# A transformer block on 8 cores: an early table load, a value remainder in two parts, and projections between the last scores and sums

**Trace summary.** One profiled execution on the slowest core, in us unless ns is written; L12 is line 12 of the kernel. 1 busy time (PEld: TensorE's weight loads), 2 busy tenths in 40 slices (PEclk: granted clock), 3 DMA queues, 4 the chain that ended last, 5 costly groups with the idle time before them and its releaser, 6 DMA issues.

```text
span 104.0 us, 2552 instructions; the slowest of 8 cores (103.1 to 104.0 us)
## 1 busy us (share of the span) xinstructions
PE 92.7 (89%) x985; PEld 71.5 (69%) x985; DVE 78.3 (75%) x169; ACT 64.7 (62%) x108; POOL 50.8 (49%) x60
## 2 busy tenths in 40 slices
PE   4996987997999999999999995999999998999910
PEld 1364435556787898887978974999657457899700
DVE  1556989769789898998989969662488835955862
ACT  0029965889699899878898894993129017463200
POOL 4160399183937959869498792000100222532520
PEclk9999999999999999999999999999999999999965
DMA  0978399979992000000000000000000000000001
GB/s 30 250 178 277 66 402 345 265 218 411 422 407 87 3 0 6 0 0 0 6 0 0 9 0 0 6 0 6 0 0 0 0 0 0 3 6 0 0 6 50
DMA packets 3637, 9.01 MB, mean 87 GB/s; under 512 B 670, under 2 KB 2216, under 8 KB 3624
## 3 DMA queue, kind: packets, MB, share of 16 engines
q1 hardware_dynamic: 3024, 8.65, 25.2%
q10 hardware_dynamic: 600, 0.17, 0.7%
HBM read 5.81 MB, written 0.13 MB: 57 GB/s over the span
## 4 chain that ended last, share of the span: by engine, by line
PE 72%; DVE 12%; issue 6%; ACT 5%; POOL 1%; POOLq 1%; DVEq 0%; ACTq 0%
PE ps L360 11%; PE ps L264 10%; PE ps L430 5%; PE ps L530 5%; PE ps L327 5%; PE ps L387 4%; PE ps L426 4%; PE ps L410 4%; PE ps L389 4%; PE ps L390 4%; DVE negp L867 3%; PE ps L353 3%; DVE p L1036 2%; PE ps L303 2%; PE ps L400 2%
## 5 line engine op out<-in xcount | busy, mean ns | idle before, releaser
L781 POOL TENSOR_TENSOR plo<-p,phi 128x512 f16<-128x512 f32 x26 | 29.7, 1163 | 11.2 <-ACT phi L628 11.2
L867 DVE TENSOR_REDUCE negp<-ps 128x2 f32<-128x1024 f32 x16 | 19.5, 1224 | 4.2 <-PE ps L327 3.5
L619 ACT ACTIVATE p<-ps 128x512 f32<-128x512 f32 x32 | 17.3, 594 | 6.5 <-PE ps L360 4.1
L628 ACT ACTIVATE phi<-p 128x1024 f16<-128x1024 f32 (+1 forms) x17 | 17.1, 1010 | 0.8
L360 PE MATMUL ps<-q,k 64*128 64x256 f32 x192 | 15.3, 281 | 0.8 <-ACT p L619 0.8
L360 PEld LDWEIGHTS ps<-q,k 64*128 64x128 f32 x192 | 14.3, 186 | 1.5 <-ACT p L619 1.0
L387 PE MATMUL ps<-val,phi 128*128 128x65 f16 x128 | 13.2, 193 | 0.7 <-issue 0.7
L389 PE MATMUL ps<-val,phi 128*128 128x64 f16 x128 | 13.1, 194 | 0.0
L390 PE MATMUL ps<-val,plo 128*128 128x65 f16 x128 | 13.1, 192 | 0.0
L387 PEld LDWEIGHTS ps<-val,phi 128*128 128x128 f16 x128 | 11.7, 96 | 1.8 <-issue 1.1
L389 PEld LDWEIGHTS ps<-val,phi 128*128 128x128 f16 x128 | 11.8, 97 | 0.1
(11 more groups left out here) (156 smaller groups left out, 209.7 us busy)
## 6 DMA issues: line engine op xcount, KB each, us to landing
wf<-in_wf SPq DMA_DIRECT2D x3, 768.0 KB, 6.0
wfr<-wf SPq DMA_DIRECT2D x3, 768.0 KB, 12.3
wv<-in_wv SPq DMA_DIRECT2D x1, 512.0 KB, 6.5
wf<-in_wf SPq DMA_DIRECT2D x1, 512.0 KB, 10.1
wo<-in_wo SPq DMA_DIRECT2D x1, 512.0 KB, 11.3
wfr<-wf SPq DMA_DIRECT2D x1, 512.0 KB, 11.1
wqk<-in_wk SPq DMA_DIRECT2D x2, 192.0 KB, 7.1
wqk<-in_wq SPq DMA_DIRECT2D x2, 192.0 KB, 7.1
```

Of the source, the lines that this page charges most:

```text
L619: act.activation(p32[:, c, h, :], ps[:, st_bank("s", n), :], ACT.Exp, scale=1.0 / ROOT)\
L628: act.activation(phi[j % 2][:, c, h, :], p32[:, c, h, :], ACT.Copy).then_inc(s["phi_made"], 1)
L781: pool.tensor_tensor(plo[j % 2][:, c, h, :], p32[:, c, h, :], phi[j % 2][:, c, h, :], ALU.subtract)\
L867: dve.tensor_reduce(negp[:].rearrange("p (h w) -> p h w", h=2)[:, :, t], ps[:, bank:bank + 2, :], AX, ALU.max, negate=True).then_inc(s["ma ...
```

**Timings so far.**

| | before |
|---|---|
| time, median of 3 runs | 106.66 us |
| the profiled execution: its own time / its span (slowest core) | 105.98 / 104.0 us |
| spans of the 8 cores | 103.1 to 104.0 us |
| granted TensorE clock, mean of each core | 0.978 to 0.992 |
| busy: TensorE, VectorE, ScalarE, GpSimd | 92.7, 78.3, 64.7, 50.8 us |
| chain that ended last: TensorE, VectorE, issue, ScalarE | 72%, 12%, 6%, 5% |

**Task.**

```python
# x: (4, 512, 128); 16 heads of 64
def attn_ref(x, ...):
    q = heads(_ln(x, lnq_s, lnq_b) @ Wq + bq)      # k, v alike, each with a norm of its own
    scores = einsum('bhqd,bhkd->bhqk', q, k) / sqrt(128)
    p = softmax(scores + mask)                     # triu(k=S-1): one masked element per head
    att = einsum('bhqk,bhkd->bhqd', p, v)
    h = att @ Wo + bo + x
    y = _ln(h, lnm_s, lnm_b)
    return gelu(y @ W1 + b1) @ W2 + b2 + h
def ffn_ref(x, ...):
    h = silu((x @ w1.T) * w1_s) * ((x @ w2.T) * w2_s)
    h = gelu((h @ h1.T) * h1_s); h = gelu((h @ h2.T) * h2_s)
    return (h @ w3.T) * w3_s
x = x + _layernorm(attn_ref(_layernorm(x)))
x = x + _layernorm(ffn_ref(_layernorm(x)))
```

**Modification.** On ScalarE a small Identity activation is placed ahead of the first waits. The fourth value tile's (n = 3) rounded part and remainder, both on VectorE, are separated: the remainder now comes in step 1, between the two maxima of pair 2, and the first weighted sum waits for three remainders in place of four. In step 0 the turn of pair 1's maxima comes ahead of pair 2's keys. At the end, pair 1 is projected after the turns of step 6, pair 2 between the two halves of pair 7's scores, pair 3 between the two sums of pair 7, pair 4 after the turn of pair 6, pair 5 after the turn of pair 7, ahead of the residual; the two sums of pair 6 follow each other.

```diff
-V_NEEDED = ((4, 4), (6, 8))
+V_NEEDED = ((3, 4), (6, 8))
...
-PROJECTED = {6: (0,), 7: (1, 2, 3, 4), 8: (5,)}
+PROJECTED = {6: ((0,), (1,)), 7: ((2,), ()), 8: ((3,), (4,))}
...
                     if is_pair(i + 1) and is_pair(i + 2):
                         score_maxima(i + 1, 1)
+                    if i == LAST:
+                        project(PROJECTED[i][0])
                     if is_pair(i):
                         shifted(i, 1)
                     if i == LAST - 1:
                         score_maxima(LAST, 1)
                         values(i - 1, 1)
-                        project(PROJECTED[i])
+                        project(PROJECTED[i][0])
                     if i == 0:
                         value_tile(2)
+                        turn_maxima(1)
                         keys(2)
-                        turn_maxima(1)
                         value_tile(3)
...
                     if i == PAIRS:
+                        project(PROJECTED[i][0])
                         values(i - 1, 1)
-                        project(PROJECTED[i])
                     if is_pair(i - 2):
                         turn_att(i - 2)
                     if i == LAST:
                         values(i - 1, 0)
-                        project(PROJECTED[i])
+                    if i == LAST - 1 or i == PAIRS:
+                        project(PROJECTED[i][1])
                     if is_pair(i - 1) and i not in (LAST - 1, PAIRS):
                         values(i - 1, 1)
+                turn_att(PAIRS - 1)
+                project((PAIRS - 3,))
                 pe.wait_ge(s["xb_made"], 1)
                 for t in range(QT):
                     pe.matmul(ps[:, KB, tile(t)], ident[:], xb[:, t, :], ...)
-                turn_att(PAIRS - 1)
                 project((PAIRS - 2, PAIRS - 1)).then_inc(s["h_out"], 1)
...
+                act.wait_ge(s["half_set"], 1)
+                act.activation(warm[:], half[:], ACT.Identity)
                 act.wait_ge(s["vec_in"], 16)
                 act.wait_ge(s["z_turned"], 1)
                 act.activation(zq[:], ps[:, ZT_Q, 0:OWN_TOKENS], ACT.Identity, ...)
...
+                def values_hi(n):
+                    dve.wait_ge(s["v_out"], n + 1)
+                    t, part = V_TILES[n]
+                    dve.tensor_scalar(val[:, t, part * 8:part * 8 + 8, 0:HD],
+                                      ps[:, st_bank("v", n), :].rearrange("p (g w) -> p g w", w=HD),
+                                      v_scales[:, 0:1], None, ALU.mult).then_inc(s["v_hi_dve"], 1)
+
                 def values_lo(n):
...
                     if n == 3:
-                        dve.wait_ge(s["v_out"], n + 1)
-                        dve.tensor_scalar(at[:, :, 0:HD], ..., v_scales[:, 0:1], None, ALU.mult).then_inc(s["v_hi_dve"], 1)
                         dve.wait_ge(s["v_hi_dve"], 1)
...
                     if is_pair(i + 1):
                         maxima(i + 1, 0)
+                    if i == 1:
+                        values_lo(3)
                     if is_pair(i + 1) and i:
                         queries_lo(i + 1)
...
                     if i == 0:
                         values_lo(2)
                         keys_lo(2)
-                        values_lo(3)
+                        values_hi(3)
```

More of the change, by code:

```diff
@@ L898, in values_lo @@
                     if n == 3:
-                        dve.wait_ge(s["v_out"], n + 1)
-                        dve.tensor_scalar(at[:, :, 0:HD], ps[:, st_bank("v", n), :].rearrange("p (g w) -> p g w", w=HD),
-                                          v_scales[:, 0:1], None, ALU.mult).then_inc(s["v_hi_dve"], 1)
                         dve.wait_ge(s["v_hi_dve"], 1)
```

**Estimate beforehand.** The prediction took a chain that changes engine, ScalarE and VectorE at the head, TensorE through the middle, softmax waits at the end. Head 0.6, values 0.6 and tail 0.8 sum to 2.0 us: 106.66 to about 104.6 us, range 103.9 to 105.7.

**Outcome.** New time over old: 0.9846, so faster.

The changed kernel took 105.33 us (median of 22 runs) where the kernel before took 106.69 us (22 runs). The ratio is 0.9846, 95% interval 0.9823 to 0.9868, which is 1.6 us less. It leaves out executions over 1.5% longer than the fastest of their kernel: 8 of 22 of the changed kernel, each with one or two cores at a granted clock of 0.956 to 0.971, and 3 of 22 of the kernel before, a difference whose cause is not known. The profiled execution took 104.32 us; its slowest core has a span of 102.4 us (104.0 before), the eight cores 101.2 to 102.4 us.

A forecast was written before the change was run, and what follows sets the result against it.

The forecast's parts named there:

- the tail: After the last scores, 62.30 to 64.85 us: two projections fill TensorE's waits, about 0.95 us, some given back; counted 0.8 us.
- the value part: Ahead of the first weighted sum: TensorE's 0.7 us wait for the fourth value remainder should go; counted 0.6 us.
- the head: Between first transposes and zq: early table load leaves the path, 1.28 us, but VectorE becomes the limit sooner; counted 0.6 us.
- What is saved ahead of that stretch should arrive at its end: Middle, a third of the span to 62 us: TensorE is busy nine tenths or more, so earlier savings pass through.

**Why the prediction came out near, and the step of it that missed.**

**The measured outcome and its main cause.** The changed kernel took 0.9846 of the time (0.9823 to 0.9868), 1.6 us less. The main cause is the tail, the work between the last scores and the norm of h: with only the projections, the sums of pair 6 and the last turn put back in their old places the kernel took 0.9960 (0.9925 to 0.9995) of the time before. Between half and three quarters of the gain hang on them. The half is by the mean core, which is the span averaged over the eight cores, beside the kernel before on the same chip: it gained 2.08 us with the whole change and 1.00 us without this part. The three quarters are by the two ratios. From the shift of pair 7 to the norm of h the mean of the cores fell from 11.80 to 10.80 us. The other causes are seen in their stretches only: 0.63 us for the value part, from the first maxima to the shift of pair 2, and 0.35 us at the head in the profile compared. Against these, 0.32 us were lost in step 2, from the shift of pair 2 to that of pair 3. With the table load alone put back the ratio was 0.9857 (0.9781 to 0.9932), with the value part alone undone 0.9865 (0.9777 to 0.9952). So by the time neither of the two is shown to be worth anything by itself.

**The head (forecast 0.6 us): right in its mechanism.** The prediction took the table load of 1.28 us off the path but let VectorE's own work cap the gain. VectorE did become the limit: its way from the first normalised tile (zk) to the first maxima fell from 4.60 to 3.84 us on the slowest core, 0.76 us, not 1.28. The mean gain in this profile was only 0.35 us from the first statistics. On some cores the first weights came later than the early query part (zq) could use them: TensorE waited up to 0.6 us for them. In the other four profiles with the early load the stretch took 8.15 to 8.22 us, against 8.69 and 8.72 us in two of the kernel before, so there the term of 0.6 us was about right. With the table load put back the mean core lost 0.49 us of its gain, each gain taken beside the kernel before on its own chip; the spans alone, of two chips, differ by 0.26 us. The Trainium skill, "ScalarE: Activation LUTs", section "What ACT_TABLE_LOAD costs", states 1283 ns for the load, as measured here (1.28 us), and 1380 ns of drain with it. Here zq began 0.02 us after the load, so that no drain is seen on this path.

**The value part (forecast 0.6 us): right.** TensorE waited 0.73 us on every core before, ahead of the first weighted sum. That wait is gone in the changed kernel and is back with this part undone (0.73 us on all eight). The prediction expected 0.1 us of the 0.7 to be given back; the stretch fell by 0.63 us.

**The tail (forecast 0.8 us): right, mis-sized by 0.2 us.** Two projections fill the waits as forecast: TensorE is busy 2.40 of 2.55 us there, 1.31 before. The prediction charged a part as given back, the wait of the last sum and of pair 6's output for VectorE's last remainders. That did not come about: the slowest core shows no wait of TensorE from 62 to 73 us, as the third projection stands between the two sums of pair 7. From the last remainder to the norm the time fell from 4.59 to 3.60 us. The term was 1.0 us.

**"What is saved ahead of that stretch should arrive at its end": this step missed.** The prediction had TensorE busy throughout the middle, so that a saving at the head would pass through it whole. It did not. Near 31 us TensorE waited 0.4 to 1.5 us on three of the eight cores (on two in a second profile), for nothing that the program asks for. The slowest core of the profile lost 1.50 us there, having been the first of all to take its first maxima (11.09 us). Sixteen such waits, of 0.3 to 1.5 us, stand in six of the eight profiles. Each ended 2.2 to 2.5 us after a transfer of 0.02 MB on an instruction queue, and all of them stood ahead of the same matmul. On none of the 64 cores of the eight profiles did that matmul start less than 2.2 us after the transfer; cores whose transfer came early enough did not wait. The sum of the three terms, 2.0 us, was met by the mean core (2.08 us, on a second chip), but in part by luck, as the larger tail made up for this loss. The slowest core, which is the metric, gained 1.77 us there and the ratio says 1.6.

When the copies that round the feed-forward weights were held back until about 40 us, all eight cores of the changed kernel were free of the wait. The slowest core gained 2.42 us in place of 1.77, each beside the kernel before on its own chip, and the ratio was 0.9763 (0.9677 to 0.9850). Held back in the kernel before they brought almost nothing (0.9982, 0.9956 to 1.0008). The reading that fits is that the change brings TensorE sooner to these instructions (the matmul was due at 30.0 to 31.3 us, and started at 31.2 to 32.2 us in the kernel before), while the transfers come when the weight traffic lets them. The Trainium skill, "Runtime: NRT & Kernel Launch", section "Instruction fetch mechanics", says that the sequencer fetches instructions in blocks of 16 KiB by a DMA queue of its own, and that the cost of crossing into the next block is "mostly hidden". The size agrees with the 0.02 MB of the record, and most of the time it is hidden here too; these waits are the exception.

**What stays open.** That the transfer holds TensorE's own instructions was not shown directly, nor what fills the 2.2 to 2.5 us behind it; the one matmul, the regular distance and the held copies speak for it. The copies are not the only traffic in the way: the kernel before with its copies held still waited 0.3 to 0.6 us on three cores, where other weight loads landed late, and its transfers came no sooner than without the holding (28.4 and 28.3 us on the mean). So that run says little on whether holding helps a kernel that arrives later. The gain of holding the copies over the changed kernel, 0.65 us on the slowest core, rests on three executions on another chip and on intervals of the ratio that overlap.

**The forecast as a whole.** 104.6 us was forecast, a saving of 2.0 us; the saving was 1.6 us. The likeliest value was too low by the loss in step 2 and by the late weights at the head, less the 0.2 us that the tail brought above its term.

**What to carry to other kernels.**

Where an engine waits for a chain that cannot be made shorter, put work there whose inputs have long been ready: two small accumulations moved into two waits were worth their full 1.0 us. Price a wait taken off one engine by what the next engine in the chain can use (here 0.76 of a 1.28 us table load). And where the time is that of the slowest of several cores, look at every core after a saving in the early part. Work that arrives sooner can meet transfers, of weights or of instructions, that have not become faster, and the average can then gain more than the metric does (here 2.08 and 1.77 us).

**What the runs showed of the hardware.**

- A wait marked "issue" with all inputs long ready can follow an instruction transfer: waits of 0.3 to 1.5 us, each ending 2.2 to 2.5 us after a transfer of 0.02 MB on an instruction queue began, with the DMA engines 0.8 to 1.0 busy with weights in the 2 us up to the transfer. With the copies held, at a DMA share of 0.01 to 0.14 from 28 to 32 us on the eight cores, it did not occur.
- The same "issue" mark also hides a wait for VectorE: 0.73 us ahead of the first weighted sum on all cores, which went when one remainder less was needed. The mark alone does not tell the two apart; here the one was the same on every core, and the other came on two to four of them with changing lengths.
- A table load of ScalarE occupied it for 1.28 us both early and late. Placed early, at 3.73 us while VectorE took the statistics of x, it held nothing up: behind it ScalarE still waited 1.28 us for its first input (core 2).
- The first weights took 3.8 to 7.3 us from issue to landing, depending on the core and the execution.
